# Strip attentions: when the full-array products of a unit run, when the opening products run, and when the next batch is normed

## The chip, the cores and the metric

The kernel runs on one core of a Trainium2 chip. Its engines are TensorE (PE, whose weight loads are listed apart as PEld), VectorE (DVE), ScalarE (ACT), GpSimd (POOL) and SyncE (SP), each with its own instruction stream; they wait for each other by semaphores. The metric is the time of one execution in microseconds (us), the median of several runs. A change is judged against runs of the kernel before on the same chip.

## The reference

Input `x` has 4 batches of 512 tokens with 256 features. Eight blocks follow, each added to `x`; all eight begin with a layer norm over the features:

```
x = x + big attention(norm(x))            16 heads of 128
x = x + FFN(norm(x))                      ternary weight, with a layer norm of its own
x = x + differential attention(norm(x))   16 heads, two maps of 8 per head
x = x + FFN(norm(x))
x = x + splat attention(norm(x))          16 heads of 16, mix of plain and feature scores
x = x + mixture of experts(norm(x))
x = x + rotary attention(norm(x))         16 heads of 16
x = x + mixture of experts(norm(x))
```

All attentions are causal. The three small ones (differential, splat, rotary, in the code "rope") compute for each head, with one or two maps,

```
scores = q @ k.T        (512 x 512, keys after the query left out)
probs  = softmax(scores)
rows   = probs @ v      (two maps: a - lambda * b, or a weighted mix)
y      = concat(rows) @ Wo
```

## The kernel before, in words

The three small attentions share `build_strips`, which the change touches; the big attention and the experts are built elsewhere and only use the `Norm` class, in which functions were cut apart.

*Strips.* Four heads make a group: their q and k lie transposed in strips of 32 partitions, one strip per head, so that four heads sit in the four row groups of the PE array. A product of a strip contracts over 32 rows only (in the profile `32*128`), and products of different strips can run beside each other. A *unit* is one map of one group: 32 units in differential and splat (two maps), 16 in rope. A unit has 12 *lanes*: four heads times three kinds (`QUERY_LANES`: a score row of 512 columns; 384 and 128; 256).

*Slots.* The order of all engines is written out over slots, one after the other. In slot n PE computes the scores of lane n (`scores`, L1795), and DVE takes their row maxima (`maxima`, L2149: one instruction with the mask, and a read-out). A fixed number of slots later (`E_LAG`, 30 or 18) PE computes the same lane transposed and shifted by the maxima (`shifted_scores`, L1823), and ACT takes the exponential into `pT` (L1907). In rope the shifted scores are opened by small mask products (L1813), in splat by products that subtract the maxima (L1818); they stand after the scores of the slot. Scores use three PSUM banks, shifted scores three others, so lane n waits until lane n-3 has been read. POOL clears the future half of the diagonal tiles of `pT` (L2267) in differential and splat.

*Fills.* All other PE products are fills. They use the last two PSUM banks in turn, so a fill waits for the drain of the last but one. Per unit: `values` (pT times v, L1836, a product with 32 columns of weights, `128*32`, four beside each other), `rows` (the values transposed back, L1701), strips of q, k (and k2) and the top strip with the maxima (L1701, in splat L1736). Per batch: `fT`, `fy` (the FFN, L1716 and L1719), `xT`, the projections q, k, v (splat: qf and kf too; L1695), `oT` and `y` (L1768 and L1771). The list `plan` gives every fill its slot; within a slot PE runs scores, shifted scores, then the fills due. The values are cut in two: their first tile runs at `V_LAG`, the other tiles one slot later.

*Drains.* Each fill has an owner, ACT or DVE, which copies or combines it, in the order of `plan`, after its own lane of the slot. `rows` are drained on DVE by `finish`: reciprocal (L2159), in some units a multiply (L2162), multiply (L2167).

*Norm.* For the next batch DVE runs all statistics, their aggregation and the variance in one slot (`moments`, L205 to L212), POOL the power -1/2 (L225), and DVE all four normed tiles in a later slot (`rows` of `Norm`, L219). With an FFN ahead this is done twice a batch.

## Time and profile before

| | us |
|---|---|
| median of 3 runs | 3639.68 (3628.57 to 3642.79) |
| profiled execution | 3637.93 |
| its span, first to last instruction | 3636.3 |
| busy in the span: PE | 3445.1 (95%) |
| DVE | 1742.8 (48%) |
| ACT | 1105.8 (30%) |
| POOL | 418.2 (11%) |
| slots of differential, first to last score | 897.9 to 1390.3 |
| slots of splat | 1518.4 to 2052.1 |
| slots of rope | 2722.1 to 3005.6 |

The spans of the slots are the places on which the change works; about 1310 us of the 3636 lie in them. Times in the rows below are counted from the start of the span. An f32 matmul stands in the trace as two passes. A PE busy time counts a matmul until its modelled end, so products that run beside each other make one busy stretch; what something takes on PE is therefore read from the start of a group to the start of the next.

### The profile page before, as it was taken

What the parts mean: (1) busy time and instruction counts of PE and PEld (TensorE: products, weight loads), DVE (VectorE), ACT (ScalarE), POOL (GpSimd) and SP (SyncE); (2) the same over time, 40 slices, a digit from 0 to 9 for tenths busy, and PEclk for the clock granted to TensorE, in tenths of its full rate; (3) what the DMA queues carried; (4) which work ended last, traced back from release to release, by engine and by line L of the source; (5) the groups of instructions that cost most, each with busy time, mean ns of one, the idle gap of its engine ahead of it and who ended that gap; (6) DMA issues with size and microseconds to landing.
All of it is one profiled execution on the core that took longest, in us unless ns stands there. A gap on an engine that the chain in (4) does not pass through costs nothing. (4 is left out here: it accounts for less than half of the span.)

```text
span 3636.3 us, 51293 instructions
## 1 busy us (share of the span) xinstructions
PE 3445.1 (95%) x19198; PEld 2023.2 (56%) x19198; DVE 1742.8 (48%) x6264; ACT 1105.8 (30%) x2251; POOL 418.2 (11%) x569
## 2 busy tenths in 40 slices
PE   8999999997999998799999979999989998899998
PEld 5666666664555554555565554444446665444444
DVE  4455554554566563455655453333346554333333
ACT  2333333331355453244545521000004453100000
POOL 0000000001133243022231210000000000000000
PEclk9999999997799998799999989999999998999999
DMA  2111111110000000000000011222100001122111
GB/s 68 51 39 52 46 42 49 46 46 20 1 1 1 1 1 18 7 1 1 2 1 1 1 56 18 46 33 47 18 16 1 1 2 57 13 33 47 32 32 32
DMA packets 32835, 89.13 MB, mean 25 GB/s; under 512 B 6004, under 2 KB 9716, under 8 KB 30328
## 3 DMA queue, kind: packets, MB, share of 16 engines
q1 hardware_dynamic: 29160, 76.38, 9.2%
q0 software_dynamic: 3472, 9.97, 0.9%
q8 instruction: 136, 2.23, 0.3%
q14 instruction: 67, 0.55, 0.0%
HBM read 67.33 MB, written 2.10 MB: 19 GB/s over the span
## 5 line engine op out<-in xcount | busy, mean ns | idle before, releaser
L2149 DVE CUSTOM_DVE_ANT_0 splat_added<-bank,strip_mask 128x384 f32<-128x384 f32 (+3 forms) x512 | 227.4, 488 | 189.2 <-PE bank L1795 188.5
L2149 DVE CUSTOM_DVE_ANT_0 differential_added<-bank,strip_mask 128x384 f32<-128x384 f32 (+3 forms) x512 | 229.6, 488 | 154.2 <-PE bank L1795 150.6
L1795 PE MATMUL bank<-differential_k_strip,differential_q_strip 32*128 32x512 f32 (+3 forms) x1024 | 265.3, 495 | 5.6 <-DVE differential_q_rows L2149 4.6
L592 DVE COPY big_pT<-bank 128x128 f32<-128x128 f32 (+3 forms) x256 | 125.4, 490 | 300.1 <-PE bank L423 300.1
L1823 PE MATMUL bank<-differential_top_strip,differential_k_strip 32*128 32x512 f32 (+3 forms) x1024 | 262.6, 476 | 1.4 <-ACT differential_pT L1907 1.4
L2699 ACT ACTIVATE moe_silu<-bank 128x512 f32<-128x512 f32 x64 | 38.3, 598 | 738.9 <-PE bank L2594 738.9
L529 ACT ACTIVATE big_probs<-big_masked,big_neg_max 128x128 f32<-128x128 f32 (+3 forms) x256 | 142.7, 558 | 355.3 <-DVE big_neg_max L579 355.3
L1907 ACT ACTIVATE splat_pT<-bank 128x512 f32<-128x512 f32 (+1 forms) x384 | 188.3, 525 | 199.7 <-PE bank L1823 198.4
L1907 ACT ACTIVATE differential_pT<-bank 128x512 f32<-128x512 f32 (+1 forms) x384 | 186.7, 525 | 202.3 <-PE bank L1823 201.8
L402 PE MATMUL bank<-x_normed_T,big_w 128*128 128x512 f32 x512 | 244.1, 600 | 0.8 <-ACT x_normed_T L241 0.7
L2587 PE MATMUL bank<-moe_xeT,moe_w 128*128 128x512 f32 x512 | 236.8, 605 | 0.0
L2852 DVE SCALAR_TENSOR_TENSOR x_resid<-bank,moe_share,x_resid 128x256 f32<-128x256 f32 x256 | 106.2, 477 | 181.9 <-PE bank L2632 181.9
L1795 PEld LDWEIGHTS bank<-differential_k_strip,differential_q_strip 32*128 32x128 f32 x1024 | 125.3, 197 | 105.0 <-DVE differential_q_rows L2149 59.2
L414 PE MATMUL bank<-big_kT,big_qT 128*128 128x128 f32 (+3 forms) x512 | 171.5, 437 | 0.0
L2587 PEld LDWEIGHTS bank<-moe_xeT,moe_w 128*128 128x128 f32 x512 | 92.0, 189 | 139.6 <-issue 139.6
L431 PE MATMUL bank<-big_pT,big_v 128*128 128x512 f32 (+3 forms) x512 | 154.8, 447 | 14.0 <-DVE big_pT L592 14.0
L2831 DVE TENSOR_TENSOR moe_hT<-bank,moe_silu 128x512 f32<-128x512 f32 x64 | 44.3, 692 | 244.1 <-ACT moe_silu L2699 244.1
L2149 DVE CUSTOM_DVE_ANT_0 rope_added<-bank,strip_mask 128x512 f32<-128x512 f32 (+3 forms) x256 | 116.0, 488 | 92.6 <-PE bank L1795 90.0
L2631 PE MATMUL bank<-moe_w,moe_hT 128*128 128x256 f32 x512 | 154.5, 383 | 2.7 <-DVE moe_tailT L2843 2.7
L2632 PE MATMUL bank<-moe_w,moe_tailT 112*128 112x256 f32 x512 | 154.4, 382 | 0.0
L431 PEld LDWEIGHTS bank<-big_pT,big_v 128*128 128x128 f32 x512 | 99.0, 195 | 98.7 <-issue 59.5
L579 DVE CUSTOM_DVE_ANT_0 big_masked<-bank,big_late 128x128 f32<-128x128 f32 (+3 forms) x256 | 120.2, 486 | 53.3 <-issue 53.3
(389 smaller groups left out, 6760.3 us busy)
## 6 DMA issues: line engine op xcount, KB each, us to landing
big_w<-in_big_w SPq DMA_DIRECT2D x64, 449.0 KB, 3.2
moe_w<-in_moe_w SPq DMA_DIRECT2D x16, 1248.0 KB, 5.6
moe_rep<-moe_softT SPq DMA_DIRECT2D x128, 128.0 KB
big_wo<-in_big_wo POOLq DMA_DIRECT2D x64, 128.0 KB, 2.3
moe_sw<-in_moe_shared SPq DMA_DIRECT2D x2, 1088.0 KB, 5.3
out<-x_resid SPq DMA_DIRECT2D x1, 2048.0 KB, 7.5
x_resid<-in_x POOLq DMA_DIRECT2D x1, 1536.0 KB, 7.7
x_resid<-in_x SPq DMA_DIRECT2D x1, 512.0 KB, 3.9
```

The lines of the kernel that those rows point to most:

```text
L402: last = nc.tensor.matmul(c.bank[:, (QV, K)[part], :], cols(k), c.xnT[:, k, :], start=(k == 0), stop=(k == KD - 1))
L414: nc.tensor.matmul(c.bank[:, bank, 0:width], qT[:, slot, i * P:width], kT[:, slot, 0:width], start=True, stop=True).then_inc(s_filled.sem, 1)
L431: mm = nc.tensor.matmul(c.bank[:, OTB, j * P:T], v[:, slot, j, :], pT[:, slot, j, j * P:T], start=(j == 0), stop=(j == NT - 1))
L529: nc.scalar.activation(probs[:, i, 0:width], masked[:, i % 2, 0:width], ACT.Exp, bias=neg_max[:, slot, i:i + 1], scale=-1.0, accum_out=tot ...
L592: nc.vector.tensor_copy(pT[:, slot, 0:i + 1, i * P:(i + 1) * P], c.bank[:, TB, 0:(i + 1) * P].rearrange("p (j q) -> p j q", q=P))\
L1795: last = nc.tensor.matmul(bank[:, at:at + (i + 1) * P], queries[rows, i * P:(i + 1) * P], keys[rows, 0:(i + 1) * P], start=True, stop=True)
L1823: last = nc.tensor.matmul(bank[:, at:at + T - i * P], keys[rows, i * P:(i + 1) * P], queries[rows, i * P:T], start=(kind == "differential" ...
L1907: nc.scalar.activation(pT[:, u % 2, j, LANE_AT[lane_kind]:LANE_AT[lane_kind] + width], c.bank[:, E_BANKS[lane % len(E_BANKS)], 0:width], A ...
L2149: last = nc.vector.tensor_tensor_reduce(scratch, bank[:, at:at + width], mask[:, T - width:T], 1.0, -3e38, ALU.add, ALU.max, top)
L2587: nc.tensor.matmul(c.bank[:, bank, :], cols(e, "w1", start=k * W1 + (i + 1) * P, n=P), xeT[:, u % 2, k, :], start=(k == 0), stop=False)
L2631: nc.tensor.matmul(out, hT[:, u % 2, t * P:(t + 1) * P], cols(e, "down"), start=True, stop=False)
L2632: last = nc.tensor.matmul(out, tailT[:, u % 2, t * P:(t + 1) * P], cols(e, "low", slice(0, WITH_TAIL)), start=False, stop=True)
```

## The change

Fills no longer lie in single slots all over a unit: every one is due in slot 4 or slot 10 of a unit (counted modulo 12), and there `rank` sets the order. The values are not cut in two any more. Rows run 12 slots after their values, behind the values of the next unit. The products that open shifted scores, with the wait for the exponential of lane n-3, run ahead of the scores of the slot. The norm's parts for the next batch are spread over ten slots: four statistics, aggregation and variance, one slot without, four normed tiles. The reciprocal of the row sums has two buffers. The features of the splat are made later, nearer to their strips.

```diff
-    V_LAG = LANES + E_LAG + (2 if selected else 1)
-    V_GAP = 1
-    ROWS_LAG = V_LAG + V_GAP + 2
-    OUT_LAG = ROWS_LAG + {"rope": 2, "splat": 3, "differential": 16}[kind]
+    V_LAG = LANES + E_LAG + 4
+    ROWS_LAG = V_LAG + LANES
+    OUT_LAG = ROWS_LAG + {"rope": 6, "splat": 6, "differential": 18}[kind]
...
-    MOMENTS, NORMED, FIRST_T, PROJECT = {"rope": (-44, -42, -38, -34), "differential": (-60, -57, -52, -48),
-                                         "splat": (-90, -87, -82, -78)}[kind]
+    MOMENTS, FIRST_T = {"rope": (-43, -32), "differential": (-37, -26), "splat": (-73, -62)}[kind]
...
+    FED_Y, FED_T, FED_MOMENTS = MOMENTS - 1, MOMENTS - 7, MOMENTS - 19
+    NORMED, FED_NORMED = MOMENTS + 2 * NT + 2, FED_MOMENTS + 2 * NT + 2
...
-    ARGUED, BENT = -62, -40
+    ARGUED, BENT = -36, -24
...
-            plan += [(first - 3 - 2 * (len(strips) - i), f"{what} strip", b, g) for i, what in enumerate(strips)]
+            for i, what in enumerate(strips):
+                plan.append((first - (2 if i == 2 or i == 1 and kind == "rope" else 8), f"{what} strip", b, g))
...
-            plan += [(u * LANES + V_LAG + V_GAP, "values", b, at), (u * LANES + ROWS_LAG, "rows", b, at)]
-        plan += [(out + k, "oT", b, k) for k in range(KD)]
-        plan += [(out + 2 + half, "y", b, half) for half in range(2)]
-    plan.sort(key=lambda f: f[0])
+            plan += [(u * LANES + V_LAG, "values", b, at), (u * LANES + ROWS_LAG, "rows", b, at)]
+        plan += [(out, "oT", b, k) for k in range(KD)]
+        plan += [(out + 6, "y", b, half) for half in range(2)]
+
+    def rank(what):
+
+        order = ("values", "rows", f"{topped} top strip", "q strip", "k strip", "k2 strip")
+        return order.index(what) if what in order else len(order)
+
+    plan.sort(key=lambda f: (f[0], rank(f[1])))
...
-                    last = values(bank, b, part, range(1, NT))
+                    if not selected:
+                        after(pe, exp_done, LANES * (b * per_batch + part + 1))
+                    last = values(bank, b, part, range(NT))
...
+                if 0 <= slot - E_LAG < lanes:
+                    open_shifted(slot - E_LAG)
                 if 0 <= slot < lanes:
                     scores(slot)
                 if 0 <= slot - E_LAG < lanes:
                     shifted_scores(slot - E_LAG)
...
+                    for feeding, first, reads in (((True, FED_MOMENTS, None),) if fed else ()) + ((False, MOMENTS, "fy"),):
+                        turn, at = turn_of(b, feeding), slot - batch_slot(b) - first
...
+                        if 0 <= at < NT:
+                            norm.stats(dve, turn, b, at)
+                        if at == NT:
+                            norm.variance(dve, turn, feeding)
...
+                        if NT + 2 <= at < 2 * NT + 2:
+                            norm.row(dve, turn, b, at - NT - 2)
```

`open_shifted` is the part of `shifted_scores` up to the opening products, cut out as it was; `stats`, `variance` and `row` are the parts of `moments` and `rows`. New line numbers are some 10 to 17 higher: scores L1808, shifted scores L1840, values L1853, transposes L1712.

PE, differential, the last slots of a unit before: k2 strip, then scores (`L1795`) and shifted scores (`L1823`) with the two parts of the values (`L1836`) between them. `differential_k_rows` is the source of the k2 strip, `differential_pT` holds the exponentials.

```order
L1701 MATMUL bank<-ident,differential_k_rows 128x128 x4
L1795 MATMUL bank<-differential_k2_strip,differential_q_strip 128x256
L1823 MATMUL bank<-differential_top_strip,differential_k2_strip 128x512
L1836 MATMUL bank<-differential_pT,differential_v_rows 32x512 x4
L1795 MATMUL bank<-differential_k2_strip,differential_q_strip 128x256
L1823 MATMUL bank<-differential_top_strip,differential_k2_strip 128x512
L1836 MATMUL bank<-differential_pT,differential_v_rows 32x384 x4
L1836 MATMUL bank<-differential_pT,differential_v_rows 32x256 x4
L1836 MATMUL bank<-differential_pT,differential_v_rows 32x128 x4
```

The same place now: the last slots of a run of six, then values, rows (`differential_ovT` holds the values) and k2 strip in one piece.

```order
L1808 MATMUL bank<-differential_k2_strip,differential_q_strip 128x256
L1840 MATMUL bank<-differential_top_strip,differential_k2_strip 128x512
L1808 MATMUL bank<-differential_k2_strip,differential_q_strip 128x256
L1840 MATMUL bank<-differential_top_strip,differential_k2_strip 128x384
L1840 MATMUL bank<-differential_top_strip,differential_k2_strip 128x128
L1853 MATMUL bank<-differential_pT,differential_v_rows 32x512 x4
L1853 MATMUL bank<-differential_pT,differential_v_rows 32x384 x4
L1853 MATMUL bank<-differential_pT,differential_v_rows 32x256 x4
L1853 MATMUL bank<-differential_pT,differential_v_rows 32x128 x4
L1712 MATMUL bank<-ident,differential_ovT 128x128 x4
L1712 MATMUL bank<-ident,differential_k_rows 128x128 x4
```

The lone slots between k2 strip, first tile and other tiles are gone; all three fills follow on each other, the rows of the unit before among them.

PE, rope, two slots before: scores, the opening products of the mask (`strip_future`), shifted scores; a q strip between the slots.

```order
L1795 MATMUL bank<-rope_k_strip,rope_q_strip 128x384
L1795 MATMUL bank<-rope_k_strip,rope_q_strip 128x128
L1813 MATMUL bank<-strip_eye,strip_future 128x32 x4
L1823 MATMUL bank<-rope_top_strip,rope_k_strip 128x256
L1701 MATMUL bank<-ident,rope_q_rows 128x128 x4
L1795 MATMUL bank<-rope_k_strip,rope_q_strip 128x384
L1795 MATMUL bank<-rope_k_strip,rope_q_strip 128x128
L1813 MATMUL bank<-strip_eye,strip_future 128x32 x4
```

Two slots of rope now, of a run without a fill between them:

```order
L1825 MATMUL bank<-strip_eye,strip_future 128x32 x4
L1808 MATMUL bank<-rope_k_strip,rope_q_strip 128x384
L1808 MATMUL bank<-rope_k_strip,rope_q_strip 128x128
L1840 MATMUL bank<-rope_top_strip,rope_k_strip 128x512
L1825 MATMUL bank<-strip_eye,strip_future 128x32 x4
L1808 MATMUL bank<-rope_k_strip,rope_q_strip 128x384
```

The opening products moved from behind the scores to ahead of them.

DVE, differential, the statistics of a next batch before, in one slot between the maxima (`ISA` on `differential_added`, with a read-out after each):

```order
L205 BN_STATS stats<-x_resid 128x6 x4
L207 MEMSET wait_mark 128x1
L209 BN_AGGR mean_var<-stats 128x2 x4
L212 TENSOR_SCALAR var_eps<-mean_var 128x4
L2149 ISA differential_added,differential_q_rows<-bank,strip_mask 128x384
```

The first two of the four statistics now:

```order
L202 BN_STATS stats<-x_resid 128x6
L2160 ISA differential_added,differential_q_rows<-bank,strip_mask 128x384
L2160 ISA differential_q_rows 128x1
L2160 ISA differential_added,differential_q_rows<-bank,strip_mask 128x128
L2160 ISA differential_q_rows 128x1
L202 BN_STATS stats<-x_resid 128x6
```

Each statistic now stands behind one lane's maxima, and so does each normed tile later.

## Rows read from the trace of the kernel before

**Rows 1.** Busy us of each engine by window (us), with (count); then PE clock.

```profile
897.00:1391.00 494.00, 487.93 (x3586) 271.01 (x3584) 294.89 (x1237) 232.57 (x461) 159.27 (x207) 0.94 0.00 1
897.00:941.00 44.00, 41.04 (x122) 22.28 (x120) 22.31 (x98) 4.96 (x9) 1.01 (x1) 0.54 0.00 0
```

**Rows 2.** Waits of PE, 897 to 1391 us: total us, times, longest.

```profile
PE bank L1795 <- DVE differential_q_rows L2149: 4.6, 5, 1.3
```

**Rows 3.** Timeline of PE, two differential units: start us, us, engine, line, operation.

```profile
1115.16 0.66 PE L1701 MATMUL bank<-ident,differential_ovT 128*128 128x128 f32 x4
1115.75 0.69 PE L1795 MATMUL bank<-differential_k_strip,differential_q_strip 32*128 32x512 f32 x1
...
1118.71 0.66 PE L1701 MATMUL bank<-ident,differential_q_rows 128*128 128x128 f32 x4
1119.30 0.58 PE L1795 MATMUL bank<-differential_k_strip,differential_q_strip 32*128 32x384 f32 x1
...
1120.38 0.66 PE L1701 MATMUL bank<-ident,differential_k_rows 128*128 128x128 f32 x4
...
1124.00 1.07 PE L1836 MATMUL bank<-differential_pT,differential_v_rows 128*32 128x512 f32 x8
1125.00 0.48 PE L1795 MATMUL bank<-differential_k_strip,differential_q_strip 32*128 32x256 f32 x1
...
1126.06 1.50 PE L1836 MATMUL bank<-differential_pT,differential_v_rows 128*32 128x384 f32 x24
1127.49 0.48 PE L1795 MATMUL bank<-differential_k_strip,differential_q_strip 32*128 32x256 f32 x1
...
1128.58 0.66 PE L1701 MATMUL bank<-ident,differential_ovT 128*128 128x128 f32 x4
...
1140.96 0.66 PE L1701 MATMUL bank<-ident,differential_ovT 128*128 128x128 f32 x4
```

**Rows 4.** Timeline of DVE in the first of these units.

```profile
1115.85 0.26 DVE L2159 RECIPROCAL differential_row_inv<-bank 128x16 f32<-128x16 f32 x1
1116.15 0.24 DVE L2162 TENSOR_SCALAR differential_row_inv<-differential_row_inv,differential_small 128x16 f32<-128x16 f32 x1
...
1116.90 0.69 DVE L2149 CUSTOM_DVE_ANT_0 differential_added<-bank,strip_mask 128x512 f32<-128x512 f32 x1
...
1117.52 0.69 DVE L2149 CUSTOM_DVE_ANT_0 differential_added<-bank,strip_mask 128x512 f32<-128x512 f32 x1
...
1120.46 0.56 DVE L2149 CUSTOM_DVE_ANT_0 differential_added<-bank,strip_mask 128x384 f32<-128x384 f32 x1 [0.61 <-PE bank L1795]
...
1121.16 0.55 DVE L2149 CUSTOM_DVE_ANT_0 differential_added<-bank,strip_mask 128x384 f32<-128x384 f32 x1
...
1123.68 0.42 DVE L2149 CUSTOM_DVE_ANT_0 differential_added<-bank,strip_mask 128x256 f32<-128x256 f32 x1
```

**Rows 5.** Timeline of PE, a v projection and the slot behind it.

```profile
1107.63 1.95 PE L1695 MATMUL bank<-differential_wv,x_normed_T 128*128 128x128 f32 x16
1109.51 0.58 PE L1795 MATMUL bank<-differential_k_strip,differential_q_strip 32*128 32x384 f32 x1
```

**Rows 6.** Timeline of PE and DVE, splat: rows two units apart, and a split operation.

```profile
1940.97 0.66 PE L1701 MATMUL bank<-ident,splat_ovT 128*128 128x128 f32 x4
...
1941.34 0.23 DVE L2089 CAST splat_top_rows<-splat_tops 128x32 bf16<-128x32 f32 x1
...
1967.84 0.66 PE L1701 MATMUL bank<-ident,splat_ovT 128*128 128x128 f32 x4
```

**Rows 7.** Timeline of PE, rope: rows one unit apart, and opening products.

```profile
2852.65 0.66 PE L1701 MATMUL bank<-ident,rope_ovT 128*128 128x128 f32 x4
...
2857.88 0.26 PE L1813 MATMUL bank<-strip_eye,strip_future 32*128 32x32 bf16 x4
...
2866.26 0.66 PE L1701 MATMUL bank<-ident,rope_ovT 128*128 128x128 f32 x4
```

**Rows 8.** Timeline of DVE, four statistics of a next batch.

```profile
1071.94 1.40 DVE L205 BATCH_NORM_STATS2 stats<-x_resid 128x6 f32<-128x256 f32 x4
```

More of the change, by code:

```diff
@@ L198, in __init__, with stats, variance @@
         self.xT_ready = c.counter("xT_ready", KD)
-    def moments(self, dve, turn, batch=None, twice=False):
+    def stats(self, dve, turn, batch, t):
+        nc = self.c.nc
+        nc.vector.bn_stats(self.c.stats[:, t, :], self.c.x_cols(batch, t * D, D)).then_inc(self.stats_done.sem, 1)
+    def variance(self, dve, turn, twice=False):
         c, nc = self.c, self.c.nc
-        batch = turn if batch is None else batch
-        for t in range(NT):
-            nc.vector.bn_stats(c.stats[:, t, :], c.x_cols(batch, t * D, D)).then_inc(self.stats_done.sem, 1)
         dve.wait_ge(self.stats_done.sem, self.stats_done.at(turn, NT))
@@ L1444, in build_strips @@
         if fed:
-            plan += [(start + FED_T + k, "fT", b, k) for k in range(KD)]
-            plan += [(start + FED_Y + 2 * half, "fy", b, half) for half in range(2)]
-        plan += [(start + FIRST_T + k, "xT", b, k) for k in range(KD)]
-        at = start + PROJECT
-        made = (("q", QH), ("k", KH), ("v", VH))
-        if kind == "splat":
-            made = (("q", QH), ("k", KH), ("qf", D), ("kf", D), ("v", VH))
-        for what, n in made:
-            for part in wide(n):
-                plan.append((at, what, b, part))
-                at += 2
+            plan += [(start + FED_T, "fT", b, k) for k in range(KD)]
+            plan += [(start + FED_Y, "fy", b, half) for half in range(2)]
+        plan += [(start + FIRST_T, "xT", b, k) for k in range(KD)]
+        plan += [(start + at, what, b, part) for what, n, at in made for part in wide(n)]
         for g in range(NG):
             first = start + g * span
-            plan += [(first - 3 - 2 * (len(strips) - i), f"{what} strip", b, g) for i, what in enumerate(strips)]
+            for i, what in enumerate(strips):
+                plan.append((first - (2 if i == 2 or i == 1 and kind == "rope" else 8), f"{what} strip", b, g))
             plan.append((first + span + 4, f"{topped} top strip", b, g))
@@ L1706, in fill @@
                 bank = m_bank(n)
-                if n >= 2 and what != "values":
+                if n >= 2:
                     wait_drained(pe, *plan[n - 2][1:])
@@ L1807, in shifted_scores @@
                 rows = slice(STRIP * j, STRIP * (j + 1))
-                s = b * NG + g
                 bank = c.bank[:, E_BANKS[lane % len(E_BANKS)], :]
-                for i, at in () if selected else KEY_LANES[lane_kind]:
-                    for part in range(NT):
+                for i, at in KEY_LANES[lane_kind]:
+                    for part in range(0 if selected else NT):
                         first = at + part * STRIP
@@ L1858, in _ @@
                     shifted_scores(slot - E_LAG)
-                u, at = divmod(slot - V_LAG, LANES)
-                if at == 0 and 0 <= u < units:
-                    n = number[("values", *divmod(u, per_batch))]
-                    assert plan[n - 2][0] < slot
-                    wait_drained(pe, *plan[n - 2][1:])
-                    if not selected:
-                        after(pe, exp_done, LANES * (u + 1))
-                    values(m_bank(n), *divmod(u, per_batch), range(1))
                 for f in due(slot):
@@ L2211, in _ @@
                         setup_differential()
-                if kind == "splat" and first_of(MOMENTS):
+                if kind == "splat" and first_of(MOMENTS + NT):
                     spread_splat()
```

72 lines of the change are left out of this document (37 added, 35 removed).

## The prediction

> **What bounds the kernel now.** I read the stretches by engine first. While the differential attention runs its slots, PE is busy 487.9 of 494 us and DVE 294.9 [rows 1]. Then the waits: over that stretch PE stands idle for DVE's maxima 4.6 us in all [rows 2]. So PE is the engine that sets the end. But a busy PE is not a PE at its peak, so I went on to the timeline of one unit [rows 3].
>
> There the transposed rows start at 1115.16 and the next ones at 1128.58: 13.42 us for 12 slots. In between PE leaves the 32-row strips of its array five times and comes back: for the strips q, k and k2 (q: 1118.71 to 1119.30, .59), the first tile of the values (1124.00 to 1125.00, 1.00) and their other tiles (1126.06 to 1127.49, 1.43); the rows themselves are the sixth visit (.59). The reader is to see two things. A lone visit is dear: four passes of 128 columns inside a run of sixteen cost 1.88/4 = .47 [rows 5], alone .59, so .12 is for the change of array shape. And a lone slot is dearer still: between 1125.00 and 1126.06 one slot takes 1.06, between 1119.30 and 1120.38 two together take 1.08. Slots use different row groups of the array and overlap, but only with neighbours.
>
> Last DVE's timeline [rows 4]: a 512-wide maximum starts .62 after the one before (1116.90, 1117.52), a 384+128 pair takes .70 (1120.46 to 1121.16), a 256 one .42, .43 with its read-out. Twelve lanes: 4x(.62+.70+.43) = 7.0 us. Finishing the rows takes 1.05 (1115.85 to 1116.90), or .27 less in a unit without the multiply at 1116.15. There are three score banks, so the scores of slot n wait for the maximum of lane n-3. In the run of four from 1115.75 to 1118.71 (2.96) the fourth slot could only come when DVE, held by the finishing, was through the first lane. Short runs go at PE's pace, longer ones at DVE's.
>
> **The change part by part.** *Visits, differential.* Per two units there were 10 (4 for values, 2 for rows, q, k, k2, top), now there are 4. Before, the unit with strips paid 2.43 + 4x.59 = 4.79, the other 2.43 + 2x.59 = 3.61. Values in one piece: 2.43 less one shape change, 2.30. Now one gathering is values and rows, 2.30 + .59 = 2.89, with k2 behind it 3.36; the other is top alone, .59, or q and k, 1.06. Both units: 7.90 after 8.40.
>
> *Slots, differential.* Before: 13.42 - 4.79 = 8.63 and (1140.96 - 1128.58) - 3.61 = 8.77. Now there are two runs of six. Run 1 stands behind the rows: DVE finishes them until 1.16 after the run's start, then come lanes of .43, .62 and .62, to 2.83; the sixth slot starts at 2.88 and takes 1.06 as a last slot does: 3.94, or 3.67 with the shorter finish, 3.8 on the mean. Run 2: a 384+128 score reaches DVE 1.16 after PE starts it (1119.30 to 1120.46), three lanes of .70 follow, the sixth slot starts at 3.32 and ends at 4.38. Together 8.2 a unit after 8.7. So two units go from 25.80 to 24.3, -.75 a unit: far less than the lone slots suggest, since inside a run DVE becomes the pace. 27 of 32 units are steady: -20. Bounds for the two runs: below, every slot at the pair's .54, 6.5; above, DVE without any overlap (third rival), 10.4.
>
> A rule of the Trainium skill bears on this place. The rows show DVE's lane at .62 to .70 and PE's unhindered slot at .54 [rows 3, 4]. "TensorEngine Tiling (Array Packing)", section PSUM Bottleneck, says that tiling speeds up TensorE but not the emptying of PSUM, which may then become the limit. The trace agrees as far as that one fourth slot goes. By the rows, with the two engines still overlapping across the gatherings, the sum is the one here; by the rule taken whole, DVE would rule the unit and nothing would be won by packing PE, the third rival's case.
>
> *Splat.* Two units take 1967.84 - 1940.97 = 26.87 [rows 6]. Visits before 4.86 + 5x.59 = 7.81, now 2x2.89 + .59 + 1.06 = 7.43. Slots before 19.06. Now 2x(3.94 + 4.38), and in one run 1 the split of the maxima, which stands behind lane 23: five operations such as that at 1941.34, .23 and a link each, 1.3; and .1 at each run's end for the opening products: 18.3. So -1.1 for two units, 14 steady pairs: -15. *Rope.* One unit takes 13.61 [rows 7]. Visits 2.43 + 4x.59 = 4.79, now 3.36 + 1.06; slots 8.82, now 3.67 + 4.38 + .2. -.95, 13 steady units: -12.
>
> *Opening products ahead of scores.* Four of the rope's take .26 [rows 7], in another row group than the scores beside them; in a run they fall into the wait for DVE. I take nothing; without that cover it is up to .26 a slot. They bring the wait for the exponential of three lanes before ahead of the scores too, and all later products queue behind it. ACT's lanes are no longer than DVE's and ACT idles in the gatherings, so nothing for that.
>
> *New waits in a gathering.* Two banks serve all fills, so a third fill waits for the drain of the first. k2 behind values and rows needs ACT's copy of the values, which has the .59 of the rows to run in: about .1. Where projections stand behind strips it may be 1 us, a few times a batch. While PE waits the scores behind it wait, and DVE with them.
>
> *Splat's features* are made nearer to the strips that read them: 16 slots lie between the exponentials of the features and the strips, before 33. POOL has some 17 us there and I take it to be in time; if not, a few us, three times. No DMA is moved.
>
> *FFN, projections, outputs of a batch.* The fills are the same as before and now ride on the two gatherings. Each saves its shape change: 14 in differential, 20 in splat, 12 in rope, three batches, .12 each: -17. The norm's work on DVE stays (four statistics 1.40 [rows 8], four normed rows about as much, twice a batch where there is an FFN). In lumps it stopped the scores once; dealt out it lengthens runs that already go at DVE's pace. I take no gain; bounds 2.8 a turn either way.
>
> *Start.* The first 44 us of the differential's slots ran at .54 of the clock, so mostly at its lower level of 1.2 GHz, with PE busy 41.0 and DVE 22.3 [rows 1]. The next batch's FFN and projections stood there; now their first piece comes 40 slots in. If about half of those 41.0 us were fills, they cost 10 less at 2.4 GHz. I take -11 for the three attentions, between 0 and -25.
>
> Sum: -20 -15 -12 -17 -11 = -75. The profiled execution took 3637.9 (span 3636.3, 1.6 around it), 1.8 under the median of 3639.7. So 3563 by its own time, 3565 by the median; I say 3563.
>
> **The rivals.** *First, runs at PE's pace.* At .54 a slot a unit's runs fall to 6.5, another 1.7 in 68 steady units, 116: 3447. For it: the pairs in rows 3. Against: three score banks and lanes of .62 and more on DVE. *Second, no change.* Run ends, drains of the two banks and norm pieces take back what a unit gains: 3625 to 3650. For it: DVE's hold inside the run of four. Against: the lone slots of 1.06 and the second shape change of the values go for certain. *Third, slower: gatherings and DVE's lanes add up.* If DVE runs empty in each gathering and starts cold behind it, a unit costs 7.0 of lanes, 1.05 of finishing, twice 1.16 until the first score is there, and 3.95 of visits: 14.3 after 12.9. 68 units, +95, less 28 for start and batches: 3705. It decides once less than 1.0 of a unit's DVE time overlaps with PE's other work; I count 2.2 (1.16 where the first score comes while DVE finishes, .8 of lanes 2 to 4 in the second gathering, .2 in the first).
>
> **How the numbers follow.** My case .68, its own range 3520 to 3605; first rival .12, second .12, third .08. What a measurement of this kernel can tell from no change is about 0.5%, 18 us. Faster: the first rival, nearly all of my case and a little of the second, .82; same .10; slower .08. The range 3480 to 3645 takes in the second rival and leaves out the other two, .2.
>
> **What would show it.** Right: a differential pair near 24.3, a splat pair near 25.8, a rope unit near 12.7; four visits a pair; the sixth slot of a run released by DVE. Wrong: two runs of six near 6.5 together (first rival) or near 10 (third); fills that stand for a drain by more than .5 in every unit; a granted clock below 1.0 in steady units.

## The result, and the profile after

Over 20 executions of each, the changed kernel takes 3622.89 us (3605.42 to 3633.78) and the kernel before 3630.95 (3621.6 to 3642.79): a ratio of 0.9969, interval 0.9956 to 0.9981. It is faster by 0.3%, less than what was called a difference, and far from the 3563 forecast. The profiled execution took 3628.19, its span 3626.6. Its page, busy time by engine and the row of the granted clock in 40 slices:

```profile
PE 3420.9 (94%) x19198; PEld 2069.2 (57%) x19198; DVE 1730.0 (48%) x6264; ACT 1113.3 (31%) x2251; POOL 418.8 (12%) x569
PEclk9999999997799997789999889999989898999999
```

By the first and last score, the slots of the differential went from 492.4 to 494.6 us (898.3 to 1392.9), those of splat from 533.7 to 524.3 (1515.6 to 2040.0), those of rope from 283.5 to 296.3 (2700.8 to 2997.1). So splat gained, rope lost, the differential stood still. Busy time by window (columns as in [rows 1], the clock third from the end): the slots behind the start of differential, splat and rope, first after, then before.

```profile
945.30:1393.00 447.70, 439.46 (x3395) 266.36 (x3397) 259.20 (x1114) 225.94 (x439) 151.42 (x197) 0.97 0.01 1
1556.00:2040.00 484.00, 468.80 (x3962) 303.95 (x3964) 285.54 (x1208) 253.19 (x485) 134.26 (x180) 0.96 0.01 1
2757.00:2997.00 240.00, 229.73 (x2520) 158.84 (x2514) 129.27 (x558) 117.25 (x224) 2.01 (x2) 0.94 0.01 2
```

```profile
944.80:1390.00 445.20, 442.10 (x3434) 245.52 (x3432) 270.50 (x1131) 225.94 (x449) 158.26 (x206) 0.98 0.01 1
1556.00:2052.00 496.00, 484.34 (x3954) 289.95 (x3953) 292.54 (x1223) 249.40 (x481) 134.04 (x180) 1.00 0.01 1
2741.00:3005.00 264.00, 257.03 (x2753) 169.30 (x2753) 153.85 (x654) 127.63 (x246) 2.02 (x2) 1.00 0.01 2
```

The reader is to see the clock: behind the starts of splat and rope it stood at its full 2.4 GHz before, and now it falls to 1.2 GHz now and then, .96 and .94 on the mean.

Next a steady pair of differential units, the answer to [rows 3] (timeline of PE: start, us, engine, line, operation):

```profile
1314.94 0.66 PE L1712 MATMUL bank<-ident,differential_q_rows 128*128 128x128 f32 x4
1315.53 0.58 PE L1808 MATMUL bank<-differential_k_strip,differential_q_strip 32*128 32x384 f32 x1
...
1320.12 2.36 PE L1853 MATMUL bank<-differential_pT,differential_v_rows 128*32 128x512 f32 x32
1322.41 0.66 PE L1712 MATMUL bank<-ident,differential_ovT 128*128 128x128 f32 x4
1323.00 0.48 PE L1808 MATMUL bank<-differential_k_strip,differential_q_strip 32*128 32x256 f32 x1
...
1326.91 0.66 PE L1712 MATMUL bank<-ident,differential_q_rows 128*128 128x128 f32 x4
...
1327.93 0.58 PE L1808 MATMUL bank<-differential_k_strip,differential_q_strip 32*128 32x384 f32 x1
...
1331.40 0.45 PE L1808 MATMUL bank<-differential_k_strip,differential_q_strip 32*128 32x256 f32 x1
...
1332.46 2.36 PE L1853 MATMUL bank<-differential_pT,differential_v_rows 128*32 128x512 f32 x32
...
1336.12 0.48 PE L1808 MATMUL bank<-differential_k_strip,differential_q_strip 32*128 32x256 f32 x1
...
1340.52 0.66 PE L1712 MATMUL bank<-ident,differential_q_rows 128*128 128x128 f32 x4
```

The pair takes 1340.52 - 1314.94 = 25.58; before 25.80; forecast 24.3. The four gatherings are there as planned: .59, 2.88, 1.02, 3.66, together 8.15 (forecast 7.90 and .1). The runs between are 4.59, 3.91, 4.53 and 4.40, together 17.43, where 16.4 was forecast and 17.40 stood before. VectorE in the same pair (idle time before in brackets, and its releaser):

```profile
1316.70 0.56 DVE L2160 CUSTOM_DVE_ANT_0 differential_added<-bank,strip_mask 128x384 f32<-128x384 f32 x1 [0.69 <-PE bank L1808]
...
1323.11 0.26 DVE L2170 RECIPROCAL differential_row_inv<-bank 128x16 f32<-128x16 f32 x1 [2.91 <-PE bank L1712]
...
1329.10 0.56 DVE L2160 CUSTOM_DVE_ANT_0 differential_added<-bank,strip_mask 128x384 f32<-128x384 f32 x1 [1.12 <-PE bank L1808]
...
1331.17 0.08 DVE L2160 DVE_READ_ACCUMULATOR2_ANT differential_q_rows<- 128x1 f32 x1
...
1335.45 0.26 DVE L2170 RECIPROCAL differential_row_inv<-bank 128x16 f32<-128x16 f32 x1 [2.91 <-PE bank L1712]
...
1336.85 0.42 DVE L2160 CUSTOM_DVE_ANT_0 differential_added<-bank,strip_mask 128x256 f32<-128x256 f32 x1 [0.41 <-PE bank L1808]
1338.04 0.69 DVE L2160 CUSTOM_DVE_ANT_0 differential_added<-bank,strip_mask 128x512 f32<-128x512 f32 x1 [0.76 <-PE bank L1808]
```

VectorE runs dry beside every gathering: these six gaps are 8.8 us of the 25.58. The last of them, .76, lies inside a run, behind the fresh k2 strip; otherwise VectorE waits little in the runs. In the run from 1327.93 the sixth slot starts at 1331.40, .15 after VectorE has read out its third lane (1331.17 and .08): there VectorE releases it, as forecast.

### The profile page after: what moved, and what is told of

Same layout as the page of the kernel before. It is cut to its first block and busy times, and to the rows that moved or that the text cites. A ratio compares the mean times of both kernels' runs of the same rounds, so it can differ in the third digit from the quotient of the medians.

```text
span 3626.6 us, 51617 instructions
## 1 busy us (share of the span) xinstructions
PE 3420.9 (94%) x19198; PEld 2069.2 (57%) x19198; DVE 1730.0 (48%) x6264; ACT 1113.3 (31%) x2251; POOL 418.8 (12%) x569
## 5 line engine op out<-in xcount | busy, mean ns | idle before, releaser
L1840 PE MATMUL bank<-differential_top_strip,differential_k_strip 32*128 32x512 f32 (+3 forms) x1024 | 269.6, 482 | 1.6 <-ACT differential_pT L1918 1.6
L1808 PE MATMUL bank<-differential_k_strip,differential_q_strip 32*128 32x128 f32 (+3 forms) x1024 | 262.3, 487 | 5.3 <-DVE differential_q_rows L2160 1.7
L1808 PEld LDWEIGHTS bank<-differential_k_strip,differential_q_strip 32*128 32x128 f32 x1024 | 136.7, 195 | 99.4 <-ACT differential_pT L1918 52.1
L1808 PE MATMUL bank<-splat_k_strip,splat_plain_strip 32*128 32x384 f32 (+3 forms) x512 | 162.1, 536 | 8.1 <-DVE splat_tops L2160 7.1
L1808 PE MATMUL bank<-rope_k_strip,rope_q_strip 32*128 32x512 f32 (+3 forms) x512 | 142.0, 503 | 13.1 <-DVE rope_q_rows L2160 12.4
```

The source lines that it names most:

```text
L1808: last = nc.tensor.matmul(bank[:, at:at + (i + 1) * P], queries[rows, i * P:(i + 1) * P], keys[rows, 0:(i + 1) * P], start=True, stop=True)
L1840: last = nc.tensor.matmul(bank[:, at:at + T - i * P], keys[rows, i * P:(i + 1) * P], queries[rows, i * P:T], start=(kind == "differential" ...
```

## The experiments

All medians with their ratio to the kernel before; "clock" is the mean granted clock of the timed executions; "pair" is two steady differential units at full clock, from rows to rows.

| kernel | us | ratio (interval) | clock | pair |
|---|---|---|---|---|
| before | 3630.95 | 1 | .954 to .961 | 25.80 |
| changed | 3622.89 | .9969 (.9956 to .9981) | .942 to .953 | 25.58 |
| rows_first | 3607.65 | .9937 (.992 to .9953) | .947 to .948 | 25.39 |
| ahead | 3592.86 | .989 (.9874 to .9907) | .952 to .953 | 25.39 |
| norm_gathered | 3608.95 | .9922 (.9899 to .9946) | .947 to .952 | 25.58 |
| opens_behind | 3617.59 | .9954 (.994 to .9969) | .947 to .952 | 25.20 |
| after_dup | 3614.28 | .9934 (.991 to .9957) | .946 to .952 | 25.58 |
| best1 | 3581.4 | .986 (.9823 to .9897) | .949 to .957 | 25.20 |
| best2 | 3584.34 | .9862 (.9844 to .9879) | .946 to .954 | 24.72 |
| og2 | 3583.82 | .9847 (.9825 to .987) | .946 to .952 | 23.91 |
| best3 | 3599.95 | .9917 (.9898 to .9936) | .944 to .948 | 24.87 |
| og3 | 3584.96 | .9884 (.986 to .9907) | .946 to .951 | 23.90 |
| after_s4 | 3829.82 | 1.0533 (1.0492 to 1.0574) | .922 to .930 | 29.03 |
| after_dear | 3831.48 | one execution | .913 | none undisturbed |
| before_dear | 3804.07 | one execution | .920 | 27.11 |
| before_ahead | 3752.95 | 1.0315 (1.0264 to 1.0366) | .943 to .954 | 27.84 |
| before_ahead5 | 3774.79 | 1.0404 (1.038 to 1.0428) | .924 to .926 | 26.30 |

**The clock, from executions of one kernel.** The changed kernel's 20 executions differ by 28 us, and time and clock go together: 3633.78 at .942, 3605.42 at .953; a straight line through all 20 is 25.5 us for .01 (correlation -.97). The kernel before, beside the experiments, does the same from 3640.62 at .954 to 3621.81 at .961. At .957, the middle of its range, the changed kernel's line is at 3596; this is an estimate, beyond the range of .942 to .953 from which the line comes. In the trace, the same gathering of the values with k2, first in a unit where the clock fell, then in one where it didn't; then busy time by window of what stood ahead of the fall, of the gathering itself, and of the same place ahead in the unit without one.

```profile
1044.50 4.05 PE L1853 MATMUL bank<-differential_pT,differential_v_rows 128*32 128x512 f32 x32
1177.36 2.36 PE L1853 MATMUL bank<-differential_pT,differential_v_rows 128*32 128x512 f32 x32
```

```profile
1034.41:1044.65 10.24, 10.14 (x84) 6.71 (x84) 7.70 (x34) 7.04 (x15) 1.94 (x4) 1.00 0.00 1
1044.65:1048.06 3.41, 3.41 (x24) 1.09 (x22) 0.00 (x0) 0.55 (x1) 0.56 (x1) 0.51 0.02 5
1167.00:1177.30 10.30, 10.20 (x88) 6.66 (x80) 7.57 (x33) 6.94 (x14) 1.86 (x3) 1.00 0.01 2
```

One fall costs 4.05 - 2.36 = 1.69 here. By that price .01 of the clock, which is 72 us more at 1.2 GHz in 3623, or 21 such falls, would be 36 us; the line has 25.5, so on the mean a fall costs less than this one (an estimate). The fall shown came behind a run of six at VectorE's pace, in which PE counts as busy 10.14 of 10.24 us, and the other unit has the same run, as busy, without a fall.

**What a run of six waits for.** Several kernels try this; in the first the rows stand ahead of the values:

```
-        order = ("values", "rows", f"{topped} top strip", ...
+        order = ("rows", "values", f"{topped} top strip", ...
```

> In a gathering the rows of the unit before now stand ahead of the values instead of behind them; nothing else differs from the changed kernel. Theory A (VectorE is the pace: it runs dry in every gathering, 2.91 us in the one with the values, and then has to finish the rows, .78 to 1.05 us, before it can serve the run behind): the finishing now falls beside the values, 2.3 us of TensorE; the run behind it falls from 3.9 and 4.4 to about 3.4, a differential pair from 25.58 to about 24.1, in all about 68 x .75 = 50 us less than the changed kernel, near 3570. Theory B (TensorE's own products are the pace, VectorE only waits): no change, 3610 to 3635. Theory C (the lower clock of the new stretches took the gain): no change of the pair in stretches at full clock, 25.6, and the total within 10 us.

3607.65, and theory A falls: the pair is 25.39, not 24.1. VectorE's timeline there: the finishing has moved beside the values (1318.40), and still VectorE waits 2.20 for the run and .25 inside it.

```profile
1318.40 0.26 DVE L2170 RECIPROCAL differential_row_inv<-bank 128x16 f32<-128x16 f32 x1 [0.62 <-PE bank L1712]
1321.32 0.42 DVE L2160 CUSTOM_DVE_ANT_0 differential_added<-bank,strip_mask 128x256 f32<-128x256 f32 x1 [2.20 <-PE bank L1808]
1323.57 0.69 DVE L2160 CUSTOM_DVE_ANT_0 differential_added<-bank,strip_mask 128x512 f32<-128x512 f32 x1 [0.25 <-PE bank L1808]
```

The run behind takes 3.91 (1320.59 to 1324.50), as in the changed kernel, so the finishing does not set it. That leaves TensorE's own passes, by exclusion. The 15 us came mostly from splat (slots 524.3 to 512.5), where a pair at full clock takes 24.85 (rows at 1898.27 and 1923.12) after 25.39; by what, was not followed.

```
-S_BANKS, E_BANKS, M_BANKS = (0, 1, 2), (3, 4, 5), (6, 7)
+S_BANKS, E_BANKS, M_BANKS = (0, 1, 2, 3), (4, 5), (6, 7)
```

> The changed kernel with four banks for scores and two for the shifted scores, instead of three and three. Theory A: VectorE can be one lane further behind TensorE, so the sixth slot of each run comes a lane earlier, .62 to .70, two runs a unit: -1.3 a unit, a differential pair near 23, the total near 3540; at the least half of that. Theory B: no change, 3610 to 3635. A rival of its own: two banks for the shifted scores make TensorE wait for each exponential (.53 on ScalarE and its way there and back), which stands ahead of the scores now; then slots are .8 to 1.0 each and the total is above 3650.

3829.82: the rival of its own. Waits of PE from 898 to 1393 us (total us, times, longest):

```profile
PE bank L1808 <- ACT differential_pT L1918: 27.0, 66, 0.7
```

Since a bank was taken from the exponentials, it says nothing on four banks for scores.

```
             def maxima(lane):
...
+                nc.vector.tensor_tensor(extra[:, lane % len(S_BANKS), :], mask[:, 0:P], mask[:, 0:P], ALU.add)
```

> The changed kernel with one more operation of VectorE for each lane, an addition of 128 columns from the mask to a buffer that nobody reads, about .2 us by the pitch of the 128-wide maxima. Theory A: VectorE has hardly any idle time in a run, so a unit grows by 12 x .2 = 2.4, a differential pair from 25.6 to near 30, the total by 68 to 80 x 2.4, to 3785 to 3815. Theory B: VectorE has over 4 us to spare in a unit of 12.8, and the additions fit in: less than .5 a unit, the total under 3660.

> The kernel before with the same addition for each lane. There VectorE's work is cut by five visits a unit. Theory A: the runs of one to two slots hide part of it and only the run of four and the finishing are at VectorE's pace: about 1 a unit, the total near 3710, clearly less growth than in the changed kernel. If VectorE were as much the pace before as after, it grows by the same 150 to 190.

Both grew, by one execution each: the changed kernel by 209 us, the one before by 173. By these totals VectorE's time is on the path nearly alike in both. But the clock was low in them (.913 and .920), and away from its falls they differ. Rows of after_dear, around a unit with a clock of .98:

```profile
1378.15 0.95 PE L1713 MATMUL bank<-ident,differential_ovT 128*128 128x128 f32 x4
...
1392.75 0.66 PE L1713 MATMUL bank<-ident,differential_ovT 128*128 128x128 f32 x4
```

The unit takes 14.60; the same one of the changed kernel takes 13.23 (1309.18 to 1322.41). It grew by 1.37 for twelve additions of .20, 2.4 in all. A pair of the kernel before grew by 1.31 at full clock, .66 a unit. So the kernel before did have room for most of the additions, and gathering put about twice as much of VectorE's time on the path, though not all of it. The rest of both totals goes with the lower clock and was not taken apart.

```
+                if 0 <= slot - E_LAG < lanes:
+                    shifted_scores(slot - E_LAG)
-                if 0 <= slot < lanes:
-                    scores(slot)
-                if 0 <= slot - E_LAG < lanes:
-                    shifted_scores(slot - E_LAG)
+                if 0 <= slot + 1 < lanes:
+                    scores(slot + 1)
```

> The changed kernel with the scores issued one slot earlier on TensorE (behind the shifted products of a slot stand the scores of the next one, then the gathered fills), and VectorE's maxima one slot earlier with them. Nothing is added. Theory A (what ends a run is VectorE's chain: 1.17 from the first slot behind a gathering to its first maximum, then a lane every .69): VectorE has one lane more to do in a gathering, and the second run falls from 4.53 to about 3.9, the first by about .3; a differential pair from 25.6 to about 24, the total to about 3570. Theory B (TensorE's own products set the run): the scores are only moved, the pair stays at 25.4 to 25.7 and the total at 3610 to 3630. Rival with a loss: the scores that now stand ahead of the gathering wait for the maximum of two slots before, and the gathering with them: a pair of 26 and more, over 3635.

3592.86, and the pair is 25.39, not 24. The runs that end in values do fall as theory A has it, 4.53 to 3.76 and 4.59 to 4.10; but the two others grow, 3.91 to 4.45 and 4.40 to 4.94, and take all but .19 back. At its clock of .952 the changed kernel's line is at 3609, so 16 us are gained at the same clock and 14 come with the clock. Of the 16, splat has some 9: its pair at full clock takes 24.72 (rows at 1895.75 and 1920.47) after 25.39. The same edit on the kernel before:

> The kernel before, fills in its own places, with the scores and VectorE's maxima one slot earlier and nothing else. It tells what the gathering itself is worth: the changed kernel went from 3623 to 3593 by this edit. Theory A (gathered runs are where VectorE's wait at a run's end costs, lone slots have little of it): less than 15 us, 3615 to 3635, and the gathering together with it is worth 25 to 40. Rival: the edit is worth as much without the gathering, 3595 to 3605, and the gathering nothing.

Neither: 3752.95, slower by 3.2%. Of PE's timeline there, the run of two slots ahead of the rows:

```profile
1315.68 0.58 PE L1823 MATMUL bank<-differential_top_strip,differential_k_strip 32*128 32x384 f32 x1
...
1317.60 0.66 PE L1701 MATMUL bank<-ident,differential_ovT 128*128 128x128 f32 x4
```

It takes 1.92, where [rows 3] has 1127.49 to 1128.58, 1.09. In the kernel before, scores and shifted scores of two neighbouring slots stand in four different row groups; with the scores a slot ahead the last stands in the group of the first. `E_LAG = span + 5` instead of `span + 6` puts them in four again (the values stay at their slot):

> The kernel before with the scores one slot earlier, as in the run that took 3753, and the shifted scores one slot nearer, so that neighbouring slots stand in four different row groups again. Theory of the row groups: the loss of 120 us came from the lost overlap of runs of two slots (1.08 before, 1.92 in that run); it goes, a differential pair is back from 27.8 to 25.8 or less and the total at 3600 to 3640. Rival: the loss is that of scores that stand ahead of a fill and hold it up; then it stays at 3730 to 3760.

```profile
1321.05 0.58 PE L1823 MATMUL bank<-differential_top_strip,differential_k_strip 32*128 32x384 f32 x1
...
1322.14 0.66 PE L1701 MATMUL bank<-ident,differential_ovT 128*128 128x128 f32 x4
```

The run of two is back at 1.09 and the pair at 26.30 (27.84 without), while the scores still stand ahead of the fill; so the row groups are shown for the short runs. The total is not back, 3774.79: by window its slots of differential and splat have a clock of

```profile
898.00:1417.00 519.00, 507.65 (x3584) 299.38 (x3586) 290.94 (x1238) 233.62 (x461) 158.75 (x207) 0.90 0.00 1
1536.00:2149.00 613.00, 591.98 (x4073) 356.76 (x4075) 310.18 (x1299) 256.95 (x489) 134.60 (x181) 0.86 0.00 1
```

This kernel has shorter differential pairs than before_ahead, and lost more with the clock than they won. In the gathered kernels the same distance of one slot:

> The kernel best2 with the shifted scores one slot nearer to the scores. With the scores a slot ahead, two neighbouring slots stand in row groups j+2, j+1 and j+3, j+2 of the array: the last meets the first, and only one slot at a time overlaps; one slot nearer they stand in four different groups again. Theory of the row groups: slots of .43 to .96 at the head of a run become pairs of 1.0 to 1.1, a differential pair of units falls from 24.7 by 1 to 2, the total from 3584 to 3540 to 3560. Theory of VectorE's pace alone: the runs end when VectorE is through, 24.7 stays, 3575 to 3590. The top strip now has one slot for its copy instead of two: at most .3 a group.

> The kernel og2 (all steady fills of the differential in one place of a unit) with the shifted scores one slot nearer to the scores. Theory of the row groups: the differential pair falls from 23.9 to 22 to 23, the total to 3540 to 3555. Theory of VectorE's pace alone: 23.9 stays, 3575 to 3590.

24.87 and 23.90, no shorter than 24.72 and 23.91. In og3 the runs of twelve stand where they were, 7.56 and 7.88 after 7.57 and 7.89: there the row groups are not the limit. In best3 they count a little: its four runs fall from 16.76 to 16.18, and a wait that the nearer shifted scores bring, for the copy of the top strip, takes more than that back:

```profile
1313.79 0.69 PE L1839 MATMUL bank<-differential_top_strip,differential_k_strip 32*128 32x512 f32 x1 [0.68 <-ACT differential_top_strip L1897]
```

Next, one gathering a unit instead of two (steady fills of the differential at slot 10, `E_LAG = span + 14`, strips four deep):

> The kernel best2 with all steady fills of the differential gathered in one place of a unit instead of two (values, rows, top, and all strips at the same slots; shifted scores 8 slots later, strips four deep). Theory: each run pays 1.17 until VectorE has its first scores and 1.05 for its last slot, so one run of twelve instead of two of six saves about .9 a unit less .3 for fills that stand for their two banks: differential pair 24.5 to 23.3, the stage 16 us shorter than in best2. Rival: VectorE is dry for longer, and the clock falls in runs of twelve at VectorE's pace: no gain or a loss of up to 20.

From rows to rows, two units:

```profile
1309.38 0.66 PE L1712 MATMUL bank<-ident,differential_ovT 128*128 128x128 f32 x4
...
1322.84 0.66 PE L1712 MATMUL bank<-ident,differential_ovT 128*128 128x128 f32 x4
```

With 1298.93 for the rows ahead the pair is 23.91: .81 less than in best2, for two boundaries fewer. A boundary of a run costs, as theory said, though .4 and not .6 a unit. The total stayed at 3584: a batch at full clock, eight units, is only .68 shorter (121.47, 1005.08 to 1126.55, after 122.15, 994.91 to 1117.06) where four pairs save 3.24; in the units that hold a batch's own fills the rest is lost.

**The norm.** Statistics at one slot of a gathering, normed rows at another (`MOMENTS, NORMED` at -32 and -26 in the differential):

```
-                        if 0 <= at < NT:
-                            norm.stats(dve, turn, b, at)
+                        if at == first:
+                            for t in range(NT):
+                                norm.stats(dve, turn, b, t)
```

> The changed kernel with the norm of the next batch in two lumps instead of ten slots: the four statistics at the slot of one gathering, the four normed rows at the slot of a later one, where VectorE stands idle up to 2.9 us. Theory: dealt out, each piece lengthens a slot of a run at VectorE's pace by .32 (1.01 instead of .69), eight of them 2.6 a turn, five turns a batch of the three attentions; in the gatherings they are hidden. -2.6 x 5 x 3 = -39 at the most, half of it likely: near 3600. Rival: the lumps delay the finishing of the rows and the run behind, or the pieces cost nothing where they are: 3615 to 3635.

3608.95, 14 less, and 10 to 12 less than the changed kernel's line at the same clock. VectorE, dealt out in the changed kernel: a statistic between two lanes makes the next lane late by .33. Below it the four normed rows of norm_gathered, done ahead of the finishing.

```profile
1200.27 0.42 DVE L202 BATCH_NORM_STATS2 stats<-x_resid 128x6 f32<-128x256 f32 x1
1200.60 0.54 DVE L2160 CUSTOM_DVE_ANT_0 differential_added<-bank,strip_mask 128x384 f32<-128x384 f32 x1
```

```profile
1194.66 1.84 DVE L224 TENSOR_SCALAR x_normed<-x_resid,mean_var,rstd 128x256 f32<-128x256 f32 x4
1197.66 0.26 DVE L2169 RECIPROCAL differential_row_inv<-bank 128x16 f32<-128x16 f32 x1 [1.16 <-PE bank L1711]
```

A batch of the differential, rows to rows eight units on, is 128.56 before (1115.16 of [rows 3] to 1243.72), 129.53 in the changed kernel (1137.77 to 1267.30), 125.73 here (1105.61 to 1231.34). But the batch of the changed kernel holds a fall of the clock, which the two others don't:

```profile
1218.43 4.05 PE L1853 MATMUL bank<-differential_pT,differential_v_rows 128*32 128x512 f32 x32
```

It is the gathering that takes 2.36 at full clock. Of the 3.80 between the last two batches 1.69 are this fall, so dealing out the norm cost 2.11 a batch there.

**The opening products** back behind the scores:

> The changed kernel with one part undone: the opening products of splat and rope and the wait for the exponential of three lanes before stand behind the scores of the slot again. Theory: they fall into the wait for VectorE either way: within .3%, 3613 to 3633, splat and rope stages within 3 us each. Rival: ahead of the scores they delay the first score of a run by .1 to .26 and with it VectorE's chain: behind them a splat unit gains .2 to .5 and a rope one .5, 15 to 25 us, 3600 to 3608. Other rival: behind the scores they lengthen TensorE's path by .26 a slot in rope: 3640 and more.

3617.59 at .947 to .952, on the changed kernel's line within 5 us: the total is as the theory had it. The rows show that this is a balance. A differential pair, in which the wait for the exponential alone has moved:

```profile
1310.90 0.66 PE L1712 MATMUL bank<-ident,differential_ovT 128*128 128x128 f32 x4
...
1336.10 0.66 PE L1712 MATMUL bank<-ident,differential_ovT 128*128 128x128 f32 x4
```

It takes 25.20 after 25.58. A splat pair takes 25.70 (1900.90 to 1926.60) after 25.39, two rope units 27.28 (2933.63 to 2960.91) after 26.92 (2950.94 to 2977.86). Over the steady units that is -5, +4 and +2 us.

**Work into the waits.** A duplicate of one shifted product at slot 8:

> The changed kernel with one shifted product of each unit computed twice: at the slot where TensorE waits longest for VectorE (1.22 in the second run), the products of the slot are first computed once more into the bank that they overwrite afterwards, four passes of 512 columns. It adds work to TensorE where it waits, and leaves the results as they are. Theory C (TensorE's waits bring the granted clock down, and the gathering behind them then runs at half of it): the granted clock rises from .947 towards .955, the low stretches in the splat and rope slots become fewer, and by the slope over the changed kernel's executions, 25 us for .01, the total is 3600 to 3610. Rival: the clock does not depend on it, the product costs 0 to .4 a unit: 3622 to 3650 at the same clock.

The pair stays 25.58 with four passes more, so TensorE had room at that place; the clock did not move (.946 to .952, and each time within 4 us of the changed kernel's line). What makes it fall is not settled by this.

**Versions that are faster.** Rows ahead of values, scores a slot ahead and the norm in lumps together, with rope's projections spread in best1, and with the second keys' strip early instead in best2:

```
-                plan.append((first - (2 if i == 2 or i == 1 and kind == "rope" else 8), ...
+                plan.append((first - (14 if i == 2 else 2 if i == 1 and kind == "rope" else 8), ...
```

> The changed kernel with rows ahead of the values, scores a slot ahead, the norm in two lumps in gatherings, and rope's projections of queries and keys one part a gathering instead of two (all of the next batch's preparation 12 or more slots earlier there). If the gains add up: 15 measured, 50, 25 and 10 to 15 expected, 3515 to 3530. If VectorE is not what ends the runs, 3595 to 3610. If the low clock goes with TensorE's waits, the granted clock is at .955 or more and that alone is worth 20.

> The changed kernel with rows ahead of the values, scores a slot ahead, the norm in two lumps in gatherings, and the second keys' strip of the differential made 12 slots earlier (with the first keys' projection 6 slots earlier); rope's projections are as in the changed kernel. With the second keys' strip right ahead of its use the scores waited .74 for its copy: without that a differential pair falls from 25.2 to 24.5, 16 pairs are 11 us; the spread of rope's projections gave nothing that could be seen: near 3570. If the second keys only wait elsewhere: 3580.

3581 and 3584, by the medians 1.4 and 1.3% under the kernel before and 1.1% under the changed one; the gains did not add up to 3515. The early strip gave .48 a pair, not .7.

## Why the prediction was wrong, step by step

- *PE sets the end.* Too simple. before_dear shows that VectorE's time was in part on the path before the change too, 1.31 of 4.8 in a pair.
- *Visits, differential: 7.90 and about .1.* Right: 8.15. The wait of k2 for ACT's copy is in it.
- *Slots, differential: 8.2 a unit.* This step failed: 8.72, where 8.70 stood before, and with it -20 became -3 (27 units at .11). Longer runs did away with the lone slots and lost as much to their own waits. Three parts are seen. The sixth slot of a run came 1332.46 - 1.06 - 1327.93 = 3.47 after its start and not 3.32, since the release took .15 more; twice .15 to .2. The run behind the rows I let wait for the finishing; rows_first shows that the finishing does not set it; it took 3.91 for 3.67. And the run behind k2 took 4.40 for 3.94: its second slot waits until k2, made just ahead, is copied. That wait was not on my list, though ACT's copy of the values ahead of k2 was; best2, with the strip early, is .48 a pair shorter than best1. The wait for the exponential ahead of the scores has a share in these: without it, in opens_behind, the four runs take 17.06 for 17.43. One reading was off as well: a 256-wide lane, taken at .43, lets the next begin after .34 (1331.17 to 1331.51 in the changed kernel).
- *Splat: pair 25.8.* Better at full clock: 25.4 (rows at 1931.3 and 1956.7). At full clock 14 pairs are worth 21 us, where 15 were forecast. Its slots gained 9.4 only, at a clock of .96; 5 more came between the differential's slots and splat's, and 9 between splat's and rope's.
- *Rope: unit 12.7.* Failed: 13.47. Of PE's timeline:

```profile
2956.62 1.10 PE L1712 MATMUL bank<-ident,rope_q_rows 128*128 128x128 f32 x8
...
2962.11 2.36 PE L1853 MATMUL bank<-rope_pT,rope_v_rows 128*32 128x512 f32 x32
...
2965.76 0.28 PE L1825 MATMUL bank<-strip_eye,strip_future 32*128 32x32 bf16 x5
...
2970.09 1.09 PE L1712 MATMUL bank<-ident,rope_q_rows 128*128 128x128 f32 x8
```

  The gathering with k takes 3.65, forecast 3.46, and the run behind it 4.33, forecast 3.67 and about .1: the fresh strip again. 13 units at .14 are 2 us, where 12 were forecast. With 3 and 21 the steady units are worth 26 at full clock, where 47 were forecast.
- *Opening products at nothing.* The sum held, by opens_behind, and the steps did not: the wait that now stands ahead of the scores, put at nothing, cost .19 a differential unit, and the whole move gained .16 a unit in splat and .18 in rope. That these cancel was luck.
- *Fills, -17.* About right where it can be seen nearly alone (what the norm cost in the kernel before is in it too): with the norm out of the runs, a differential batch has 125.73 - 4 x 25.58 = 23.4 over its steady pairs, before 25.4: -2.0, forecast 14 x .12 = -1.7.
- *Norm at nothing, bounds 2.8 a turn.* The bounds held (1.06 a turn in the differential, two turns a batch), the value taken did not: dealing it out takes back what the fills save.
- *Start, -11.* Did not come. From 901.2 to 945.3 the clock is .57 in the changed kernel; the fills left, and the slots alone stayed at the low level about as long. In rope the start got worse. By window, first the changed kernel, then the one before:

```profile
2700.00:2757.00 57.00, 51.10 (x315) 32.58 (x318) 33.48 (x149) 16.00 (x28) 1.01 (x1) 0.71 0.00 1
```

```profile
2722.00:2741.00 19.00, 17.35 (x61) 9.76 (x62) 11.99 (x52) 2.42 (x5) 1.01 (x1) 0.64 0.00 0
```

- *Clock.* "A granted clock below 1.0 in steady units" stood among what would make the prediction wrong, and had no price. It is the largest single miss, as far as the line can tell: 3623 against an estimated 3596 on the changed kernel's own line at the clock of the kernel before. At one clock the change is worth some 35 us, about half of the 75; the clock takes some 27 back. Why it falls more often stays open.

The second rival had much of the mechanism (run ends and norm pieces take back the gain) and nearly the time, 3623 for 3625 to 3650; but it had nothing of the clock, without which the change is worth some 35 us, so its time is in part luck. Of the third, the Trainium skill's "TensorEngine Tiling (Array Packing)", section PSUM Bottleneck, has the rule. The trace agrees in kind, as a sixth slot waits for VectorE's third lane, and not in size: 12.79 a unit, not 14.3.

## What to carry to other kernels

When small products are packed into longer runs, price each boundary of a run: until the engine behind has its first result, the lone last product, and a fresh operand's copy; here the slots of a pair took 17.43 us after 17.40, so all that the lone slots had cost came back. Put the other engine's odd work into the gaps that gathering makes, not between lanes of a run. And compare two schedules at one clock, with the executions of one kernel as the measure of what the clock does.

## What was not expected of the hardware

TensorE's clock fell to 1.2 GHz for 3.41 us while PE counted as busy for 99% of the 10 us ahead, in one unit and not in the next like it. The Trainium skill, "TensorE: Matmul & The Clock Gate", section "A second HAM failure mode: psum-queue depth-cycling", tells of clocks that go to and fro where a kernel that cycles through PSUM banks leaves TensorE small idle times. The trace agrees that the clock goes to and fro, at .94 to .97 with three banks in turn; it does not show that as the cause, as the kernel before has the same three banks and held 1.00 in splat and rope. What brings the clock down stays open: more work for VectorE and waits for ScalarE went with a lower one (.913, .922 to .930), four more passes did not raise it. And an order with no work added, before_ahead5, brought the clock of splat's slots to .86.
